# A fused attention and mixture-of-experts layer: the maximum passes of two heads and two key tiles on four groups of 32 rows, and the score tiles for the maxima on both sides of the projection

## What was changed

The selector `sel_max` has a one in rows 0, 32, 64 and 96 (plus the pair), and the copy of the turned maxima puts the rows of each head at two places 32 rows apart. A period then has four maximum passes with 32 rows each, two heads by two key tiles, ahead of the other passes of both tiles. The first score tile for the maxima stands right behind the transposed scores, the second behind the projection. The maxima of four periods are turned a period sooner, behind `attend` instead of ahead of the score tiles, and their copies stand ahead of the exponentials. Some transposes of the projection move to a place ahead of `attend`, VectorE takes the maxima before the rotary products, the spread of the inverse sums moves to the end of the period, and `o_hi` has two buffers instead of three (the size of the buffers, `spread_at` and the users of `o_hi` are left out below).

```diff
@@ -324,23 +325,22 @@
 
 
     PROJ_AT = [r for r in range(PERIODS - 1) if r % 4 != 3]
-    TURN_AT = [r + 1 for r in PROJ_AT[:-1]] + [PERIODS]
-    TURN_MAX = (3, 7, 11, 15)
+    TURN_AT = [((r + 1, 3), (r + 2, 2), (r + 1, 3))[r % 4] for r in PROJ_AT[:-1]] + [(PERIODS, 3)]
     assert len(PROJ_AT) == PROJ
     first_jobs = [("x", 0), ("proj", 0)]
     for n in range(PROJ):
         if n + 1 < PROJ:
             first_jobs.append(("proj", n + 1))
         first_jobs.append(("turn", n))
-    prep_jobs = {(4 * g - 1, 1): ("max", g, 0) for g in range(ALL // 4)}
+    prep_jobs = {(4 * g - 2, 3): ("max", g, 0) for g in range(1, ALL // 4)}
     for c in range(1, NB):
         first = (c - 1) * PERIODS
-        prep_jobs[first - 1, 2] = ("x", c, 0)
+        prep_jobs[first - 1, 3] = ("x", c, 0)
         for n in range(PROJ):
             prep_jobs[first + PROJ_AT[n], 1] = ("proj", c, n)
-            prep_jobs[first + TURN_AT[n], 2] = ("turn", c, n)
+            prep_jobs[first + TURN_AT[n][0], TURN_AT[n][1]] = ("turn", c, n)
     prep_order = sorted(prep_jobs)
-    assert len(prep_order) == ALL // 4 + (NB - 1) * (1 + 2 * PROJ)
+    assert len(prep_order) == ALL // 4 - 1 + (NB - 1) * (1 + 2 * PROJ)
     counted = [(0,) + job for job in first_jobs] + [(c, kind, n) for kind, c, n in (prep_jobs[at] for at in prep_order) if kind != "max"]
     position = {job: k for k, job in enumerate(counted)}
 
...
@@ -646,7 +646,12 @@
 
         def copy_max(g):
             act.wait_ge(max_turned, g + 1)
-            nc.scalar.activation(max_rows[:], ps_prep[:], ACT.Copy).then_inc(max_ready, 1)
+            rows = max_rows[:, g % 2, :]
+            nc.scalar.activation(rows, ps_prep[:], ACT.Copy).then_inc(max_copied, 1)
+            act.wait_ge(max_copied, g + 1)
+            for j in range(2):
+                last = nc.scalar.activation(rows[j * HD + 32:j * HD + HD, :], ps_prep[j * HD:j * HD + 32, :], ACT.Copy)
+            last.then_inc(max_ready, 1)
 
         def copy_out(n):
             act.wait_ge(pv_done, 2 * n + 2)
...
@@ -711,18 +716,20 @@
             last = b == NB - 1
             for r in range(PERIODS):
                 t = b * PERIODS + r
-                kind, c, n = job_at(t - 1, 2)
+                kind, c, n = job_at(t - 1, 3)
                 if kind == "turn":
                     stack_hi(c, n)
                 if kind == "x" and t > 0:
                     x_hi(c)
+                if kind == "max":
+                    copy_max(c)
                 if b > 0 and r == Y_COPY:
                     copy_y(b - 1)
                 exp(2 * t)
                 exp(2 * t + 1)
-                kind, g, n = job_at(t, 1)
-                if kind == "max":
-                    copy_max(g)
+                kind, c, n = job_at(t, 2)
+                if kind == "turn":
+                    stack_hi(c, n)
                 if last and r == A_BIAS:
                     act.wait_ge(set_pe2, 1)
                     nc.scalar.activation(bias_cols[:], ps_prep[:, 0:CHUNKS + ES], ACT.Copy).then_inc(set_act2, 1)
...
@@ -1055,7 +1062,9 @@
             last = b == NB - 1
             for r in range(PERIODS):
                 t = b * PERIODS + r
-                kind, c, n = job_at(t - 1, 2)
+                if b > 0 and spread_at(r - 1, 4) is not None:
+                    scale_out(b - 1, spread_at(r - 1, 4))
+                kind, c, n = job_at(t - 1, 3)
                 if kind == "turn":
                     stack_lo(c, n)
                 if kind == "x" and t > 0:
...
@@ -1064,16 +1073,17 @@
                     y_stats(b - 1)
                 if last and r == A_SHIFT:
                     shift_logits(Batch(0))
-                if b > 0 and spread_at(r, 1) is not None:
-                    scale_out(b - 1, spread_at(r, 1))
+                if t + AHEAD < ALL:
+                    maxima(2 * (t + AHEAD))
+                    maxima(2 * (t + AHEAD) + 1)
                 kind, c, n = job_at(t, 1)
                 if kind == "proj":
                     rope_products(c, n)
-                if t + AHEAD < ALL:
-                    maxima(2 * (t + AHEAD))
-                    maxima(2 * (t + AHEAD) + 1)
-                if b > 0 and spread_at(r, 2) is not None:
-                    scale_out(b - 1, spread_at(r, 2))
+                if b > 0 and spread_at(r, 1) is not None:
+                    scale_out(b - 1, spread_at(r, 1))
+                kind, c, n = job_at(t, 2)
+                if kind == "turn":
+                    stack_lo(c, n)
                 if b > 0 and r == 0:
                     inverse(b - 1)
                 if b > 0 and r == INV_HI:
...
@@ -1210,10 +1220,8 @@
 
             c, i = u // 2, u % 2
             b, pair, qt = c // PERIODS, c % PERIODS // 2, 2 * (c % 2) + i
-            if i == 0 and c % PERIODS == 0:
-                pe.wait_ge(stacked, b * PROJ + 2 * TT)
-            if i == 0 and c % PERIODS == PERIODS // 2:
-                pe.wait_ge(stacked, b * PROJ + 3 * TT)
+            if pair % (PAIRS // 2) == 0:
+                pe.wait_ge(stacked, b * PROJ + TT + (TT if pair else 0) + qt + 1)
             if ahead:
                 pe.wait_ge(exp_done, u - 2 * AHEAD + 1)
             elif c > 0:
...
@@ -1230,28 +1238,32 @@
                 last = turn(ps_prep[:, qt * P:(qt + 1) * P], neg_max[:, g % 2, qt, :], ident[:])
             last.then_inc(max_turned, 1)
 
-        def scores_t(s):
-
-            t, i, b = s // 2, s % 2, s // (2 * PERIODS)
-            pair, kt = step(s)
-            if t % 4 == 0 and i == 0:
-                pe.wait_ge(max_ready, t // 4 + 1)
+        def scores_t(t):
+
+            b, g = t // PERIODS, t // 4
+            if t % 4 == 0:
+                pe.wait_ge(max_ready, g + 1)
             if t - 1 + AHEAD < ALL:
-                pe.wait_ge(max_done, 2 * (t - 1 + AHEAD) + i + 1)
+                pe.wait_ge(max_done, 2 * (t + AHEAD))
             else:
-                pe.wait_ge(exp_done, s - 1)
-            k = k_pair[b % 2][:, pair // GP, :, kt * P:(kt + 1) * P]
+                pe.wait_ge(exp_done, 2 * t)
+            pair = step(2 * t)[0]
+            for i in range(2):
+                for j in range(2):
+                    rows = slice(32 * (2 * j + i), 32 * (2 * j + i) + 32)
+                    mm(ps_pair[i][:, j, :], sel_max[rows, pair % GP, :], max_rows[rows, g % 2, :], start=True, stop=False)
             q_hi, q_lo = q_of(b, pair, 0), q_of(b, pair, 1)
             halves = [slice(j * HD, j * HD + HD) for j in range(2)]
-            for j, rows in enumerate(halves):
-                mm(ps_pair[i][:, j, :], k[rows, 0, :], q_hi[rows, :], start=True, stop=False)
-            for j, rows in enumerate(halves):
-                mm(ps_pair[i][:, j, :], k[rows, 0, :], q_lo[rows, :], start=False, stop=False)
-            for j, rows in enumerate(halves):
-                mm(ps_pair[i][:, j, :], k[rows, 1, :], q_hi[rows, :], start=False, stop=False)
-            for j, rows in enumerate(halves):
-                last = mm(ps_pair[i][:, j, :], sel_max[rows, pair % GP, :], max_rows[rows, :], start=False, stop=True)
-            last.then_inc(st_done, 1)
+            for i in range(2):
+                kt = step(2 * t + i)[1]
+                k = k_pair[b % 2][:, pair // GP, :, kt * P:(kt + 1) * P]
+                for j, rows in enumerate(halves):
+                    mm(ps_pair[i][:, j, :], k[rows, 0, :], q_hi[rows, :], start=False, stop=False)
+                for j, rows in enumerate(halves):
+                    mm(ps_pair[i][:, j, :], k[rows, 0, :], q_lo[rows, :], start=False, stop=False)
+                for j, rows in enumerate(halves):
+                    last = mm(ps_pair[i][:, j, :], k[rows, 1, :], q_hi[rows, :], start=False, stop=True)
+                last.then_inc(st_done, 1)
 
         def attend(t):
             b = t // PERIODS
...
@@ -1395,27 +1407,28 @@
         def slot(b):
             for r in range(PERIODS):
                 t = b * PERIODS + r
-                scores_t(2 * t)
-                scores_t(2 * t + 1)
+                scores_t(t)
+                if t + AHEAD < ALL:
+                    scores(2 * (t + AHEAD))
                 if b > 0 and spread_at(r, 1) is not None:
                     spread_inverse(b - 1, spread_at(r, 1))
                 if b == NB - 1:
                     ahead(r, 1)
                 prepare(t, 1)
                 if t + AHEAD < ALL:
-                    scores(2 * (t + AHEAD))
                     scores(2 * (t + AHEAD) + 1)
-                if b > 0 and spread_at(r, 2) is not None:
-                    spread_inverse(b - 1, spread_at(r, 2))
                 if b > 0 and O_PROJ <= r < O_PROJ + PAIRS:
                     project(b - 1, r - O_PROJ)
+                prepare(t, 2)
                 if t > 0:
                     attend(t - 1)
                 if t % 2 == 0 and t > 0:
                     row_sums(t // 2 - 1)
-                prepare(t, 2)
+                prepare(t, 3)
                 if b > 0 and r == Y_COPY:
```

(23 more changed lines are left out.)

## What the kernel has to compute

```python
# attention: 16 query heads, 4 key/value heads, head size 64, LoRA rank 8
q = rope(lora(x, Wq, qA, qB)); k = rope(lora(x, Wk, kA, kB)); v = lora(x, Wv, vA, vB)
attn = softmax(einsum('bhqd,bhkd->bhqk', q, k) * 64 ** -0.5)
out = lora(einsum('bhqk,bhkd->bhqd', attn, v), Wo, oA, oB)
# experts: 64 routed (top 8, hidden size 32) and 2 shared ones (hidden size 256)
routed = sum(cw[:, e] * (silu(xf @ w1[e] + b1[e]) @ w2[e] + b2[e]) for e in range(64))
# around both
x = x + layernorm(attention(layernorm(x)))
x = x + layernorm(experts(layernorm(x)))
```

## Baseline

| what | before |
|---|---|
| median of three runs | 2622.05 us (2616.33 to 2622.63) |
| profiled execution, its time / its span | 2622.86 us / 2621.1 us |
| TensorE matmul busy | 2415.9 us (92%), 13182 instructions |
| VectorE busy | 1707.8 us (65%) |
| ScalarE busy | 1271.8 us (49%) |
| GpSimd busy | 1834.9 us (70%) |
| chain that ended last | PE 70%, DVE 11%, issue 9%, ACT 4%, POOL 4% |

### One profiled run, no edit

How to read it: one execution, slowest core, us unless ns; L and a number is a source line. 1 busy time by engine, 2 the same in 40 slices (tenths; PEclk the granted TensorE clock), 3 DMA queues, 4 the chain that set the end, 5 groups by cost and what they waited for, 6 DMA issues and landing times.

```text
span 2621.1 us, 37597 instructions
## 1 busy us (share of the span) xinstructions
PE 2415.9 (92%) x13182; PEld 1407.4 (54%) x13182; DVE 1707.8 (65%) x2851; ACT 1271.8 (49%) x1803; POOL 1834.9 (70%) x1350
## 2 busy tenths in 40 slices
PE   7899999999999999999999999999978888888887
PEld 5444454545445454544545454444456666666676
DVE  3666657576666657566665757666866767676765
ACT  1344444444444444444444444444446666666666
POOL 2577776867677777767767686777766666666666
PEclk6899999999999999999999999999999999999999
DMA  1000000000000000000000000001000000000000
GB/s 55 5 9 1 13 1 13 1 13 1 13 13 1 13 1 13 1 13 13 1 13 1 13 1 13 9 1 48 22 21 9 25 16 20 16 20 16 20 20 21
DMA packets 59391, 33.87 MB, mean 13 GB/s; under 512 B 4022, under 2 KB 58340, under 8 KB 58988
## 3 DMA queue, kind: packets, MB, share of 16 engines
q1 hardware_dynamic: 57452, 30.55, 4.1%
q10 hardware_dynamic: 1792, 1.36, 0.2%
HBM read 23.51 MB, written 8.39 MB: 12 GB/s over the span
## 4 chain that ended last, share of the span: by engine, by line
PE 70%; DVE 11%; issue 9%; ACT 4%; POOL 4%; DVEq 2%; POOLq 0%; DMA 0%; ACTq 0%; SPq 0%
PE ps_out L1265 17%; PE ps_pair L1224 6%; PE ps_pair L1247 5%; PE ps_prep L1206 4%; PE ps_pair L1253 4%; PE ps_pair L1249 4%; PE ps_pair L1251 4%; ACT probs L645 3%; DVE neg_max L875 3%; PE ps_prep L1199 3%; PE ps_sum L1277 2%; POOL gated_lo L571 2%; PE ps_post L1302 2%; PE ps_post L1292 2%; PE ps_prep L1201 2%
## 5 line engine op out<-in xcount | busy, mean ns | idle before, releaser
L875 DVE TENSOR_REDUCE neg_max<-ps_pair 128x2 f32<-128x1024 f32 x512 | 601.4, 1218 | 74.0 <-PE ps_pair L1224 73.8
L645 ACT ACTIVATE probs<-ps_pair 128x1024 f32<-128x1024 f32 x512 | 501.5, 1025 | 202.2 <-PE ps_pair L1253 200.2
L571 POOL TENSOR_TENSOR gated_lo<-gated,gated_hi 128x512 fp32r<-128x512 f32 x320 | 419.4, 1320 | 214.6 <-ACT gated_hi L698 197.8
L1265 PE MATMUL ps_out<-probs,v_sb 128*64 128x512 f32 x2048 | 506.2, 616 | 0.0
L554 POOL TENSOR_TENSOR probs_sum<-probs_sum,probs 128x1024 f32<-128x1024 f32 x128 | 304.6, 2380 | 203.1 <-ACT probs L645 203.1
L550 POOL TENSOR_TENSOR probs_sum<-probs 128x1024 f32<-128x1024 f32 x128 | 303.6, 2372 | 175.5 <-ACT probs L645 173.7
L557 POOL TENSOR_TENSOR probs_sum<-probs_sum,probs 128x1024 f32<-128x1024 f32 x128 | 302.6, 2364 | 19.0 <-POOL probs_sum L554 0.9
L845 DVE TENSOR_TENSOR rope_c<-ps_prep,cos_sb 128x256 f32<-128x256 f32 (+1 forms) x180 | 108.5, 603 | 268.7 <-PE ps_prep L1201 268.4
L655 ACT ACTIVATE o_t<-ps_out 128x512 f32<-128x512 f32 x128 | 76.4, 597 | 391.9 <-PE ps_out L1265 391.9
L1265 PEld LDWEIGHTS ps_out<-probs,v_sb 128*64 128x64 f32 x2048 | 126.7, 139 | 230.3 <-issue 221.9
L1247 PE MATMUL ps_pair<-q_block,k_pair 64*128 64x512 f32 x1024 | 230.9, 446 | 8.3 <-DVE neg_max L875 8.3
(11 more groups left out here) (201 smaller groups left out, 4532.0 us busy)
## 6 DMA issues: line engine op xcount, KB each, us to landing
x_in<-in_L_attn_x_dram SPq DMA_DIRECT2D x16, 256.0 KB, 3.2
x_again<-in_L_attn_x_dram SPq DMA_DIRECT2D x16, 256.0 KB, 3.4
x_after_attention<-y_t SPq DMA_DIRECT2D x16, 256.0 KB, 2.4
x_in<-x_after_attention SPq DMA_DIRECT2D x16, 256.0 KB, 2.9
xe_again<-x_after_attention SPq DMA_DIRECT2D x16, 256.0 KB, 3.1
out_dram<-out_sb SPq DMA_DIRECT2D x16, 256.0 KB, 2.3
sel_raw<-const_sel_dram SPq DMA_DIRECT2D x1, 1024.0 KB, 7.7
spread_raw<-const_spread_dram SPq DMA_DIRECT2D x1, 1024.0 KB, 6.9
```

The costliest lines, as they stand in the source:

```text
L571: nc.gpsimd.tensor_tensor(gated_lo[:, c % RING, :], gated[:, c % RING, :], gated_hi[:, c % RING, :].bitcast(F32), ALU.subtract).then_inc(g ...
L645: nc.scalar.activation(probs[:, s % 4, :, :], ps_pair[s % 2][:], ACT.Exp).then_inc(exp_done, 1)
L875: nc.vector.reduce_max(neg_max[:, group % 2, qt, pair % GP:P:HD], ps_pair[i][:], AX_X, negate=True).then_inc(max_done, 1)
L1265: last = mm(ps_out[HD * j:HD * j + HD, :], v_sb[b % 2][:, kt, kv * HD:(kv + 1) * HD], probs[:, s % 4, j, :], start=(kt == 0), stop=(kt == ...
```

## Forecast, written ahead of the run

The prediction took TensorE to bound the attention part. Its terms summed to 2622 - 59 + 25 + 96 + 64 - 20 = 2728 us; it stated 2725 us, slower, with a range from 2605 to 2805.

## Timing with the edit

New time over old: 1.0672, so slower.

The changed kernel takes 2796.01 us (median; 2793.44 to 2798.9) against 2621.31 us of the kernel before on the same chip: a ratio of 1.0672, 95% interval 1.0656 to 1.0688. It is 175 us slower. The profiled execution took 2797.08 us with a span of 2795.0 us.

The account below looks back on a forecast made before the run.

Parts of the forecast that it names:

- TensorE is the bound: Attention part: TensorE is busy 389.83 of 400 us in one stretch, and the chain of waits runs through it unbroken.
- One pass less saves 0.23 us a period, 59 us, and a switch from 32 to 64 rows takes back 0 to 51: Maximum passes on TensorE, 256 periods: one pair fewer saves 59 us; the tile-shape switch adds 0 to 51, counted as 25.
- The first score tile waits 0.5 us for the first exponential: Behind the transposed tiles, in 192 periods: TensorE stands 0.5 us until ScalarE's first exponential frees the bank, 96 us.
- In the 64 periods without a projection both score tiles wait, and the copy of the maxima holds up the exponentials: The second tile also waits for its exponential, and the row copy runs ahead of the exponentials: about 1 us each, 64 us.
- Present waits absorb about 20 us: TensorE's waits in the kernel before, 10 us in 400, may absorb some 20 us of the added cost.

## Review

### Why the prediction was right

The change makes the kernel 6.7% slower because TensorE, on which the attention part hangs, now asks for a score bank before ScalarE's exponential has left it. A period handles two heads and two key tiles; 192 of the 256 periods hold a part of the next sequence's projection. Before, the projection or, in the other 64, the turn of the maxima (a transpose on TensorE) stood in that place and covered the time; TensorE's named waits for the exponentials were 4.3 us and are 154.2. With the score tiles, the passes, the rotary products and the turns put back these waits fell to 7.5 us, and the kernel took 2679.5 us, 116 us less.

Measured from pass to pass, the gaps ahead of the score tiles come to 205 us: 113 at the first score tile in the 189 periods with a projection that have one, 0.60 us each on average, and 92 in the 62 without. Another 24 us are lost at half clock in fifteen periods, but the kernel before lost about 17 us in the same way at the start of eleven sequences, and these went. The shorter passes give back 10. That makes 202 us. The measured 175 are less, by the traces, because waits of TensorE went (22.7 us for the transposed input, 14.4 for the stacked queries, 6.7 for the maxima) and because there are 101 fewer changes of tile shape outside the passes (101 x 0.20, an estimate of 20 us); 33 us of waits for rotary products, stacks and the spread stand against that (4 of them there before). This count ends at 167; some 8 us are assigned to nothing.

Point by point:

- *TensorE is the bound.* Right: it was busy 389.83 of 400 us, and the gaps that opened in it showed in the time.
- *One pass less saves 0.23 us a period, 59 us, and a switch from 32 to 64 rows takes back 0 to 51.* The switch costs 0.20 us, nearly its whole range, so that the passes become only 0.04 us shorter per period (1.92 instead of 1.96 us), 10 us in all. The Trainium skill's page "TensorEngine Tiling (Array Packing)", under Key Properties, says that a change of tiling mode drains TensorE; the trace fits that, with 0.43 us from a pass to the next at a change of shape instead of 0.23.
- *The first score tile waits 0.5 us for the first exponential.* Right in place and cause; it is 0.59 us, and 113 us where 96 were counted. The 32-row passes are part of it. All of them lie ahead of the first tile, so that the first exponential starts later against TensorE's work and fewer passes are left to cover it: with the old passes in the changed order the first score tile came at 2.32 us of the period instead of 2.52, and the kernel took 2732.2 us, 64 us less. Put alone into the kernel before, the 32-row passes cost 44 us (2663.8 us). So they are a loss in either order.
- *In the 64 periods without a projection both score tiles wait, and the copy of the maxima holds up the exponentials.* Right, and the term that was most undersized: 64 us were counted, the trace shows 96.5. (In a quarter of these periods the moved spread stands between the two score tiles, and only the first one waits.) With only the turns put back the changed kernel took 2731.8 us, 64 us less, and these periods fell from 512.3 to 438.6 us. With the score tiles, the passes and the rotary products put back too, the early turn made the difference between 2733.7 and 2679.5 us, 54 us.
- *Present waits absorb about 20 us.* Of the waits before, 44 us went, more than counted, but 29 us of new ones came.

The terms of the prediction gave 106 us and the measured loss is 175, so the mechanism was right and the sizes were too small; 2796 us lies near the upper end of the stated range (2605 to 2805). The terms that were off are the periods without a projection (96.5 us instead of 64, part of it half clock, which was not foreseen), the saving of the passes (10 us net instead of 34) and the first score tile (113 us instead of 96). What the prediction didn't count at all (new waits, half clock gained and lost, fewer changes of shape, more waits absorbed) nearly cancels, and that is luck.

One reading made after the result did not hold: that the split of the score tiles could be undone by itself for 113 us. With both tiles behind the projection again the kernel took 2784.0 us, 12 us less, with executions from 2770 to 2790. The change had also moved VectorE's rotary products behind its maxima; with later score tiles these come later, and TensorE waited for the products instead (61.5 us, where it was 21.9). With the products ahead of the maxima as well it took 2753.3 us. So the parts of the change are coupled through the order of three engines, and their prices can't be added.

What stays open: with all of those parts put back, 62 us above the kernel before remain. TensorE's waits for the moved spread (37.2 us) and for both maxima at the start of a period (29.0 us, 6.7 before) are of that size, but no run took either away alone. The second doesn't come from the spread: with the 32-row passes alone, and the spread in its old place, it was 30.0 us.

### What to carry to other kernels

When a buffer goes round between engines, count from its last reader: how much work does the in-order engine have between handing the bank over and wanting it back? A matrix operation that looks out of place there may be the cover; moving it elsewhere can cost the wait that it covered (here about 0.6 us in each of 189 periods), although nothing was added. And a reordering on one engine should be priced with the order of the engines that feed it, since undoing one side alone may only exchange the wait.

### What the runs showed that was not expected

A gap in TensorE's work can cost twice. In fifteen periods of the changed kernel (the eighth and the twelfth of a sequence) the two waits for the exponentials were followed by about 3 us at roughly half the full clock. Two stretches of one of them (from:to and length in us; busy us and instructions of PE, PEld, DVE, ACT and POOL; granted clock, DMA share, GB/s):

```profile
679.00:683.50 4.50, 3.06 (x23) 1.69 (x21) 0.65 (x1) 3.71 (x5) 2.79 (x3) 1.00 0.00 0
683.60:686.60 3.00, 3.00 (x11) 1.80 (x11) 1.61 (x2) 0.59 (x2) 2.56 (x2) 0.55 0.01 3
```

TensorE was busy 3.06 of 4.5 us; then the clock was 0.55 of full, near its lower level of 1.2 GHz, and a pass took 0.43 us instead of 0.23. These periods took 9.75 to 9.90 us where most others of their kind took 8.15 to 8.26: about 1.6 us x 15 = 24 us. With the turns alone put back, or the old passes alone, stretches of 400 us show a clock of 0.99 to 1.00, against 0.97 to 0.99 in the changed kernel.

The kernel before has this too, in another place: at the start of a sequence, where its projection waits up to 1.7 us for the transposed input. Two stretches of one such period:

```profile
420.10:424.60 4.50, 2.75 (x20) 1.92 (x19) 3.78 (x5) 2.56 (x3) 3.76 (x3) 1.00 0.07 20
424.60:427.60 3.00, 3.00 (x10) 1.03 (x10) 0.42 (x1) 0.00 (x0) 1.12 (x1) 0.50 0.82 232
```

In eleven sequences this first period took 10.88 to 11.05 us, and in two others with the same wait, but at full clock, 9.40: about 17 us in all. The changed kernel doesn't have that wait, nor the half clock there; by these counts it lost some 7 us more to the clock than the kernel before.
